# Unit 0's first sweep ahead of block 1's q and keys, and products with v issued two key groups at a time

## The edit

The prologue's list is put in another order. Unit 0's first slot of sweep 1 comes ahead of the job `q` of block 1, all three slots' reductions ahead of the VectorE work on block 1's q and keys, and unit 0's maximum, its `mT` job and its DMA ahead of the job `kT` of block 1. The fills there are 18 + 8 + 4 + 28 + 12 in place of 30. `Plan` starts with unit 0's maximum at 0.9, and no longer makes those items itself. `Plan` issues the products with v of two consecutive key groups of one unit back to back (the odd last one of a unit alone), once both groups' exponentials are through in its model, and `probs` has six buffers instead of four.

```diff
--- before.py
+++ after.py
@@ -39,7 +39,7 @@
 K_WINDOW = 0, 12
 K_COLUMNS = 80
 K_TERM_AT, K_ONES_AT = 14, (12, 62)
-PROBS = 4
+PROBS = 6
 EPS = 1e-5
 SCALE = 1.0 / float(np.sqrt(HD))
 HIDE = -1e38
@@ -97,14 +97,15 @@
 ACT_TOOK = {"ln3g": .6, "z3T": .3, "mT": .2}
 POOL_TOOK = {"max": .6}
 HAND, EXP_TOOK, END_TOOK, MAX_TOOK = .3, .055, .2, 2
-GUARD_ST, FIRST_READ = .1, (-2.5, -1.9, .9)
+GUARD_ST, FIRST_READ, FIRST_MAX = .1, (-4.5, -3.8, -2.6), .9
 Q1_AT, K1_AT = 3.0, 2.0
 LEAD = 3
+PV_BATCH = 2
 ST_BANKS = 4
 FILL = 128
-FILLS = 34, 40, 30
+FILLS = 34, 40, 18, 8, 4, 28, 12
 W_ORDER = 1, 3, 2, 4
-FILL_TOOK, WARM, WARM_END = FILL / 2400, .4, .6
+FILL_TOOK, WARM, WARM_FIRST, WARM_END = FILL / 2400, .4, .9, .6
 
 
 def start_items():
@@ -117,9 +118,10 @@
             ("post", "ffn", 1), ("do", "ln2a", 1), ("job", "q", 0), ("job", "kv", 0), ("post", "q", 0),
             ("do", "ln2g", 1), ("do", "ln2d", 1), ("post", "kv", 0), ("job", "kT", 0), ("post", "kT", 0),
             ("dve", "ln2n", 0), ("act", "ln2n", 2), ("act", "ln2n", 3),
-            ("fill", FILLS[2]), ("job", "z2T", 1), ("post", "z2T", 1),
-            ("job", "q", 1), ("s1", 0), ("job", "kv", 1),
-            ("s1", 1), ("post", "q", 1), ("post", "kv", 1), ("s1", 2), ("job", "kT", 1), ("post", "kT", 1)]
+            ("fill", FILLS[2]), ("job", "z2T", 1), ("post", "z2T", 1), ("fill", FILLS[3]),
+            ("s1", 0), ("job", "q", 1), ("s1", 1), ("job", "kv", 1), ("fill", FILLS[4]),
+            ("s1", 2), ("max", 0), ("post", "q", 1), ("post", "kv", 1), ("fill", FILLS[5]),
+            ("job", "mT", 0), ("post", "mT", 0), ("sp", "max", 0), ("fill", FILLS[6]), ("job", "kT", 1), ("post", "kT", 1)]
 
 
 class Plan:
@@ -133,9 +135,9 @@
         self.misc_at = 0.0
         self.n_s1, self.n_st, self.n_pv = len(FIRST_READ), 0, 0
         self.red_end, self.exp_end, self.pv_end = list(FIRST_READ), [], []
-        self.dve = FIRST_READ[-1]
+        self.dve = 0.0
         self.q_at, self.k_at, self.v_at = {0: .5, 1: Q1_AT}, {0: .5, 1: K1_AT}, {0: .5, 1: K1_AT}
-        self.max_at, self.taken_at = {}, {}
+        self.max_at, self.taken_at = {0: FIRST_MAX}, {}
         self.turned = [0, 0]
         self.st_last = {}
 
@@ -262,12 +264,24 @@
 
     def pv_ready(self):
         s = self.n_pv
-        if s >= len(GROUP) or 2 * s + 2 > self.n_st:
+        if s >= len(GROUP):
+            return None
+        last = self.pv_batch(s)[-1]
+        if 2 * last + 2 > self.n_st:
             return None
         u, e = GROUP[s]
         if UNITS[u][0] not in self.v_at or (e == 0 and u and u - 1 not in self.taken_at):
             return None
-        return max(self.exp_end[2 * s + 1] + END_TOOK, self.taken_at[u - 1] if e == 0 and u else 0.0)
+        return max(self.exp_end[2 * last + 1] + END_TOOK, self.taken_at[u - 1] if e == 0 and u else 0.0)
+
+    def pv_batch(self, s):
+
+        u, e = GROUP[s]
+        return range(s, min(s + PV_BATCH, GROUPS_UPTO[u]))
+
+    def run_pvs(self):
+        for _ in self.pv_batch(self.n_pv):
+            self.run_pv()
 
     def run_pv(self):
         s = self.n_pv
@@ -307,6 +321,8 @@
 
         through = sum(n <= self.n_pv for n in GROUPS_UPTO)
         share = WARM_END if through == len(UNITS) else WARM
+        if not self.n_pv:
+            share = WARM_FIRST
         if not self.n_st:
             through = -1
         if through <= 0 or self.taken_at.get(through - 1, 1e9) <= self.pe:
@@ -315,7 +331,6 @@
                 self.items.append(("warm", n, through, self.n_pv == (GROUPS_UPTO[through - 1] if through > 0 else 0)))
 
     def build(self):
-        self.met(0)
         while True:
             due = [e for e in self.events if e[0] <= self.pe]
             if due:
@@ -334,7 +349,7 @@
             elif jobs:
                 self.run_job(min(jobs))
             elif pv is not None and pv <= self.pe and not self.soon(st, GUARD_ST):
-                self.run_pv()
+                self.run_pvs()
             else:
                 later = [e[0] for e in self.events] + [t for t in (s1, st, pv) if t is not None and t > self.pe]
                 if self.jobs and self.misc_at < 1e8:
@@ -510,7 +525,7 @@
             sp.wait_ge(q_zeros_ready, 1)
             for c in range(BLOCKS):
                 load_q(c)
-            for item in plan:
+            for item in start + plan:
                 if item[:2] == ("sp", "max"):
                     load_max(item[2])
                 elif item[:2] == ("sp", "out"):
```

## The computation

```python
x = x + 0.5 * ffn(layernorm(x))      # x is (4, 1024, 128); ffn: FFT, complex 128x128 product, inverse FFT, + bias
z = layernorm(x)
latent = z @ Wc_down                 # 64 wide
q = (latent @ Wq_up).reshape(B, T, 16, 8)
k, v = split(latent @ Wkv_up)        # one k and one v, 8 wide each, shared by the 16 heads
att = softmax(causal(q @ k.T / sqrt(8)))
x = x + (att @ v).reshape(B, T, 128) @ Wc_proj
x = x + 0.5 * ffn(layernorm(x))
```

## Where the time went without the edit

| what | value |
|---|---|
| time, median of 2 runs | 107.46 us (107.44 to 107.49) |
| the profiled execution: its time, and its span on the slowest core (4) | 107.76 us, 106.0 us |
| spans of the eight cores | 103.1 to 106.0 us |
| busy: TensorE, VectorE, ScalarE, GpSimd | 89.4, 71.3, 53.7, 15.6 us |
| exponentials, both source tiles (line 827) | 80, 40.9 us |
| reductions of sweep 1, both tiles (line 1002) | 48, 42.8 us |
| products with v (line 708) | 384 matmul records, 23.3 us |
| TensorE from 45 to 95 us | busy 48.3 of 50 us |
| VectorE from 45 to 75 us | busy 29.0 of 30 us |
| the 30 fills of the prologue ahead of block 1's z2T | 2.86 us |

### One profiled run, no edit

The page is one execution under the profiler, slowest core; times in us unless marked ns, Lnnn a source line. Parts: engine busy times, 40 slices in busy tenths (PEclk is TensorE's granted clock), DMA queues, the critical chain, the costliest instruction groups (busy, mean ns, idle before and its releaser), DMA issues.

```text
span 106.0 us, 2568 instructions; the slowest of 8 cores (103.1 to 106.0 us)
## 1 busy us (share of the span) xinstructions
PE 89.4 (84%) x1015; PEld 53.6 (51%) x1015; DVE 71.3 (67%) x159; ACT 53.7 (51%) x128; POOL 15.6 (15%) x54
## 2 busy tenths in 40 slices
PE   5658799835884499999999999899998999897880
PEld 5656699735851344555444334243453353354780
DVE  5256057985029977999999979999998343432640
ACT  3144321234230210876855776777767998992020
POOL 6508610053000411000000011001001002000110
PEclk9985556996799556999999999999999999999999
DMA  0940000002101200000000000000000000001001
GB/s 0 283 153 0 0 6 0 3 25 70 53 0 62 74 19 2 2 0 8 3 3 8 0 0 2 6 2 0 0 8 0 0 2 6 0 0 50 0 6 53
DMA packets 2140, 2.40 MB, mean 23 GB/s; under 512 B 464, under 2 KB 1744, under 8 KB 2128
## 3 DMA queue, kind: packets, MB, share of 16 engines
q1 hardware_dynamic: 1840, 1.78, 5.3%
q10 hardware_dynamic: 288, 0.46, 1.6%
HBM read 1.16 MB, written 0.26 MB: 13 GB/s over the span
## 4 chain that ended last, share of the span: by engine, by line
PE 65%; DVE 11%; DMA 8%; ACT 6%; issue 6%; POOL 1%; ACTq 0%; DVEq 0%; POOLq 0%
PE o_ps L708 17%; PE st L687 11%; PE s1p L666 8%; PE st L529 7%; DMA third_sb<-in_third 6%; ACT probs L827 3%; DVE mx L1002 3%; PE misc L617 2%; PE o_ps L540 2%; PE s1p L687 2%; PE st L690 2%; DVE mx_late L1002 2%; PE s1p L671 2%; DMA q_sb<-mT 2%; PE misc L600 2%
## 5 line engine op out<-in xcount | busy, mean ns | idle before, releaser
L827 ACT ACTIVATE probs<-st 128x512 f32<-128x512 f32 (+1 forms) x66 | 33.6, 549 | 13.4 <-PE st L690 9.6
L1002 DVE TENSOR_REDUCE mx<-s1p 128x2 f32<-128x1024 f32 (+3 forms) x32 | 30.7, 1018 | 8.3 <-PE s1p L671 8.0
L708 PE MATMUL o_ps<-probs,v_sb 128*32 128x256 f32 (+3 forms) x384 | 23.3, 335 | 0.4 <-DVE o_turned L1023 0.4
L687 PE MATMUL st<-q_sb,k_sb 64*128 64x512 bf16 (+3 forms) x80 | 20.2, 325 | 0.6 <-ACT probs L827 0.2
L666 PE MATMUL s1p<-k_sb,q_sb 64*128 64x512 bf16 (+3 forms) x96 | 18.3, 347 | 0.4 <-DVE mx L1002 0.2
L708 PEld LDWEIGHTS o_ps<-probs,v_sb 128*32 128x32 f32 x384 | 8.6, 108 | 9.4 <-issue 5.6
L529 PE MATMUL st<-ones 128*128 128x128 bf16 x124 | 12.1, 271 | 1.1 <-DVE ones L1015 1.1
L1002 DVE TENSOR_REDUCE mx_late<-s1p 128x2 f32<-128x1024 f32 (+3 forms) x16 | 12.1, 810 | 0.1
L529 PEld LDWEIGHTS st<-ones 128*128 128x128 bf16 x124 | 10.3, 125 | 3.3 <-issue 2.0
L687 PEld LDWEIGHTS st<-q_sb,k_sb 64*128 64x128 bf16 x80 | 6.6, 93 | 10.2 <-ACT probs L827 7.0
L690 PE MATMUL st<-eyes,hide 64*128 64x128 bf16 x56 | 9.1, 216 | 0.0
(11 more groups left out here) (130 smaller groups left out, 102.1 us busy)
## 6 DMA issues: line engine op xcount, KB each, us to landing
x_sb<-in_x SPq DMA_DIRECT2D x2, 256.0 KB, 5.9
q_sb<-q_parts SPq DMA_DIRECT2D x8, 64.0 KB
first_sb<-in_first ACTq DMA_DIRECT2D x1, 256.0 KB, 5.7
q_sb<-q_parts SPq DMA_DIRECT2D x8, 32.0 KB
out<-out_sb SPq DMA_DIRECT2D x2, 128.0 KB, 1.9
third_sb<-in_third ACTq DMA_DIRECT2D x1, 192.0 KB, 6.4
second_sb<-in_second SPq DMA_DIRECT2D x1, 168.0 KB, 6.3
q_sb<-mT SPq DMA_DIRECT2D x8, 4.0 KB
```

The source lines that it names most:

```text
L687: done = mm(st_bank[bank][:, off:off + P * (BSTEPS - first)], k_sb[half(f), P * j:P * (j + 1)], q_sb[half(f), c, g, first:, :].rearrange(" ...
L708: last = mm(o_ps[32 * h:32 * h + 32, QT * first:BLK_OWN], v_sb[:, j, :], pr, start=(e == 0 and n == 0), stop=(e == len(S2[c]) - 1 and n == ...
L827: nc.scalar.activation(probs[:, s % PROBS, f, 0:width], st_bank[item[2]][:, 0:width], ACT.Exp, scale=SCALE).then_inc(exp_done, 1)
L1002: last = v.tensor_reduce(dst[:, :, i % BSTEPS], s1p[n % 2][:, :].rearrange("p (f w) -> p f w", f=PAIRS)[:, :, off:off + width], axis=AX.X, ...
```

## Measured

Slower: a run takes 3.4% more time than it did.

The changed kernel is slower. Its median is 111.6 us (110.36 to 114.87, 11 runs) against 107.74 us (106.63 to 110.18, 10 runs) for the kernel before on the same chips, the ratio is 1.034, 95% interval 1.027 to 1.040, or some 3.6 us. The profiled execution took 111.23 us; its slowest core's span is 109.5 us, against 106.0 before. All ratios, and the counts of executions given beside them, leave out executions in which one die ran slower than the other; three profiles of the experiments (pairs alone, maximum first with single products, late pairs) are of such ones and are used only for two lengths that lie behind the prologue.

What follows compares the result with a forecast made beforehand. From about 37 us VectorE's sweep 1 reductions and TensorE were to bound the kernel until the last reduction, then TensorE and ScalarE. Gains of 2 + 1.2, about 3.2 us, took 107.46 to 104.3 us, range 102.4 to 106.5.

Steps and rivals of the forecast that it cites:

- two gains: Start and products with v: 2 us from earlier sweep 2, 1.2 us from paired products, about 3.2 us together.
- The first reduction about 2 us earlier: Prologue, VectorE: the first of unit 0's three reductions to run about 2 us earlier than 31.22.
- The DMA near 34 to 35, the first scores of sweep 2 at about 37.5: Start of sweep 2: unit 0's maximum issued to DMA near 34 to 35, first scores some 4 us earlier than 41.83.
- Unit 1's reductions start at most 0.5 to 1 us earlier, and they fix the end of sweep 1: Sweep 1, VectorE: block 1's keys turned at about the same time, so this start gains at most 0.5 to 1 us.
- 2 of the 4 us: Start of sweep 2: scores some 4 us earlier, TensorE gaining useful work in 35 to 40; 2 us reach the end.
- 0.1 us saved for each merger, 1.6 us of TensorE: Products with v in pairs save 16 of 40 changes between products and scores; perhaps 1.2 us reach the end.
- the second term: Products with v in pairs: perhaps 1.2 us of TensorE's 1.6 us saved reach the end, as reductions limit the rest.
- The strongest way to the other side: Added fills and later keys delay unit 1's reductions by a microsecond, paired products hold back scores and exponentials: 108.5 us.

Runs made afterwards that it cites:

- pairs alone: Kernel before plus products with v in pairs and six probability buffers, old prologue: 110.23 us median over 4 runs, one comparable (108.03 beside 107.19), no ratio.
- maximum first with single products: Changed kernel with unit 0's maximum's DMA ahead of block 1's q, single products, four buffers: 107.59 us median, ratio 0.995 on before.
- late pairs: Changed kernel with the maximum's DMA ahead of block 1's q, pairs only once all of sweep 1 is issued: ratio 1.000 on before (0.989 to 1.011).

## Looking back

### Why the prediction was wrong

**The main cause of the measured outcome** is that both parts of the change, which were to gain, each lose about 2 us: the products in pairs, and the new order of the start. Two lengths show it: sweep 1, from unit 1's first reduction to the last one, and the last stage, from there to the last output operation of VectorE.

The start: with the new order alone, and products issued singly as before, the kernel ran 1.6% over the kernel before (interval 0.2% to 3.1%). The new order computes unit 0's maximum and its scores of sweep 2 earlier, but the maximum waits on SyncE behind block 1's q, TensorE stands 1.36 us at the scores that need it, and behind these stand 11 fills and only then the sweep-1 matmuls that VectorE, which sets the end of sweep 1, waits for. VectorE idles 1.5 us on seven cores of the changed kernel, and 2.93 us on the slowest, where the clock was at 0.50 for the next 3.3 us. With nothing changed but the maximum's DMA, issued ahead of block 1's q, sweep 1 fell from 44.9 us (46.13 on the slowest core) to 43.52 on all eight.

The pairs: once that DMA is moved, pairs against single products cost 2.5 us on every core, 0.9 us in sweep 1 (43.52 for 42.63) and 1.6 us in the last stage (24.06 for 22.43). On the profiled slowest cores of the kernels before and after the last reduction ends 2.2 us later and the last stage is 1.65 us longer, 3.85 us together; the spans differ by 3.5 us. With the DMA moved and single products the loss is gone: the ratio was 0.995 (0.987 to 1.004).

The prediction was 104.3 us (102.4 to 106.5), faster by two gains: 2 us from the start, 1.2 us from the pairs.

**"The first reduction about 2 us earlier"** held: 2.4 us.

**"The DMA near 34 to 35, the first scores of sweep 2 at about 37.5"** failed: 36.88 and 38.67. The maximum was ready at 34.81, as foreseen, but the prediction never asked what SyncE had in its list ahead of it.

**"Unit 1's reductions start at most 0.5 to 1 us earlier, and they fix the end of sweep 1"** held in its first half (0.61 us). The second half is the sentence that should have carried the sum: what VectorE gains or loses after that start is what counts, and the prediction put nothing there. It took 2 of the 4 us by which sweep 2 starts earlier as gained at the end. This is the step that failed. Sweep 2 did start 3.2 us earlier, and nothing of it was left at the end; VectorE lost 1.5 us of idle time or more at the start of sweep 1 instead. In every kernel with single products all through 29 exponentials were left after the last reduction, whether sweep 2 began at 41.83 (before) or at 38.07 (the new start alone), and the last stage was 22.42 or 22.43 us. Even with the maximum's DMA moved and single products, which is the start as it was meant, sweep 1 was only 0.7 us shorter than before (42.63 for 43.32 us) in place of the 2 us.

**"0.1 us saved for each merger, 1.6 us of TensorE"** was right as a count of TensorE's time and wrong as a gain: the 1.2 us that were to reach the end are the second term that failed, with a loss of 1.6 to 2.5 us in their place. One product held TensorE for 0.57 us, a pair of such for 1.00 us in the chain of waits, 0.14 us less than two. But TensorE did not use it. Busy time of the products (line 708 before, 723 after) and of fills (line 540, 555) from 45 to 95 us; the columns are PE and PEld busy, clock, DMA share and GB/s. Before:

```profile
45.00:95.00 50.00, 20.61 (x336) 7.43 (x336) 1.00 0.01 2
...
45.00:95.00 50.00, 1.77 (x13) 0.85 (x13) 1.00 0.01 2
```

After:

```profile
45.00:95.00 50.00, 14.84 (x280) 7.42 (x280) 1.00 0.01 3
...
45.00:95.00 50.00, 5.69 (x46) 2.79 (x46) 1.00 0.01 3
```

Fewer products are done in the same stretch (280 records for 336), and fills rose from 13 to 46. With pairs ScalarE at times has no scores to work on (1.18 us at 78.06 to 79.24, with at most 0.84 us at a time there before), and 33 exponentials are left after the last reduction in place of 29. With pairs only while sweep 1 is issued the last stage was 24.00 us, with pairs only after it 23.20, with none 22.43. Why the late pairs cost their 0.8 us stays open. The loss could be read ahead of any run from `Plan`, the kernel's own model of the engines: the last time that it reaches is 65.5 us for the kernel before, 65.8 with the new start and single products, 68.0 with pairs alone and 69.0 for the changed kernel. It has nothing of the wait on SyncE.

**"The strongest way to the other side"**, fills and later keys that push unit 1's reductions back and pairs that hold scores back, at 108.5 us, named pairs rightly. Its first part did not happen: the keys were turned at 35.73 (35.92 before) and unit 1's reductions came earlier. The fills that stood in VectorE's way were not those added to the prologue but the 11 of `Plan`, placed for a wait that had already passed; they took 0.79 us, and 1.36 us at the low clock. In the kernel with the DMA moved the same 11 open no gap at that place. The range ended at 106.5 and the chance given to slower was 0.05; a change that puts new work ahead of the engine that sets the end deserved far more.

### What to carry to other kernels

Before work is moved forward on an engine that takes its list in order, follow its input through every list it passes, the DMA issuer's too: an item that is ready but stands behind one that waits stops all that stands behind its consumer. Count a gain only on the engine that sets the end of the stage, here VectorE's reductions; three microseconds gained on sweep 2 were worth nothing at the end, and 1.5 us in which VectorE stood made sweep 1 1.4 us longer. Look at all cores before a length of the slowest is taken for the kernel's: here 1.2 us of sweep 1 was that core's clock. Joining items to save switches is paid for where a third engine lives off what would have stood between them.

### What the runs showed of the hardware

Whether the clock fell behind the same short idle time differed from core to core. In the changed kernel TensorE stood 1.29 to 1.36 us at one place on all eight cores; the granted clock behind it was 0.50 for 3.3 us on one core and 1.00 on seven. With the new start alone it was 0.50 on two cores and 1.00 on six, behind 1.31 to 1.37 us. In the kernel with the maximum's DMA moved, which has no such stand, it was 1.00 there on all eight. At 0.50 the same 11 fills took 1.36 us in place of 0.79, and the wait of VectorE behind them was 2.93 us in place of 1.5. What decides between the cores is not shown. The kernel before had the low clock there too (0.50 from 36.6 to 38.6 us, 0.55 from there to 41.8, on the slowest core), but with sweep 1 ahead of the scores in the list VectorE stood only 0.70 us. So the order of the list makes the gap, and the low clock makes it longer.

A DMA on SyncE's queue that moves 4 KB took 1.74 us from issue to landing, and the q DMAs ahead of it held SyncE 0.70 and 0.72 us each.
